# Eight-core two-layer network on Trainium2: the last experts with weights as resting operand, in one block with the recurrence, and square roots on ScalarE

## The chip, the cores and the metric

One Trainium2 chip, 8 cores, one launch. The metric is the time on the device in microseconds (us) of the slowest core. The cores don't talk to each other: each computes one of two sequences through the layers and at the end its own block of 128 of that sequence's 512 tokens.

## What is computed

Four stages, each followed by `x = layernorm(x + stage(x))` over the 256 features:

```python
x = _layernorm(x + L0_attn(x))   # A: attention, 16 heads of 16
x = _layernorm(x + L0_ffn(x))    # B: attention, 16 heads of 128, then M: 4 experts, GELU, top 2
x = _layernorm(x + L1_attn(x))   # C: a selective recurrence over 16 states
x = _layernorm(x + L1_ffn(x))    # D: 8 experts, top 2
```

The last one, which is called D here, is

```python
probs = softmax(x @ Wr); topk_w, topk_idx = top_k(probs, 2); topk_w /= sum(topk_w)
for i in range(8):
    w_i = sum(topk_w * (topk_idx == i))
    output += w_i * ((silu(x @ Wg[i]) * (x @ Wu[i])) @ Wd[i])
```

with 256 inner features (`F`), in float32. All eight experts are computed for all 128 tokens; the weights of the experts that were not chosen are zero.

## The kernel before

It is written by hand, engine by engine. Each stage is one or two `nc.Block()`s. Inside a block every engine runs its own list of instructions in the order of the code and waits on named counters (`sem`); between two blocks all engines meet. Tiles named `bank[n]` are the eight banks of PSUM. Stage A is one block, B one, M one, C one and D one.

**Layernorm.** VectorE takes mean and variance of a tile of 128 tokens (`norm_stats`), adds epsilon (`norm_var`, or `norm_vars_twice`, which makes two variances at once), and later subtracts and scales (`norm_apply`, L147, in two halves of two tiles each). Between the two GpSimd raises the variance to the power -0.5 (`pool_rstd`, L156; `pool_rstd_twice`, L161). This happens at the end of A (L161, two halves), of B (L156, two halves), of M (L161, two halves), of C and of D (L156, one tile each). In A, B and M the normalised tiles go to TensorE, which turns them (L175 in A and B) or moves them with a matmul against a shifted identity (L1157, `moves`, M). At the end of C the tile is written to `res` (L1692), turned by TensorE (L1474) and copied to `xT` (L1695), from which D starts.

**Fill.** `keep_busy(pe, dst, n)` (L168) issues n matmuls whose result nobody reads.

**D.** TensorE computes the router's logits (L1764, `xT` rests and 8 columns move), then for each expert e:

- `ups(e)` (L1774): the tokens `xT` rest in the array, the 512 columns of the gate and up weights move; the result has tokens on the partitions. Two calls, each of two passes of 512 columns, as a float32 matmul is issued here as two records each of weight load and matmul.
- ScalarE applies silu to the gate half (L1819), VectorE multiplies it by the up half and by the token's routing weight (L1841) into `d_hid`.
- `turn(e)` (L1783): TensorE turns `d_hid` in two pieces, ScalarE copies it out to `d_hidT` (L1813).
- `downs(e)` (L1790): `d_hidT` rests, the 256 columns of the down weights move; all eight experts add up in one PSUM bank.

TensorE's order is `ups(e)`, `turn(e-2)`, `downs(e-3)`. VectorE meanwhile computes the routing weights (a chain of 17 small operations from L1010 to L1042) ahead of its first L1841. After the last `downs` VectorE adds the residual (L1844), and the layernorm and the store follow (L1849, L1756). The expert weights `d_up` and `d_dn` are loaded during C.

Of the kernel before, what the change touches and what calls it, by code (L numbers as in the profile page):

```python
# [5 lines left out]
ALU = mybir.AluOpType  # L6
ACT = mybir.ActivationFunctionType
# [10 lines left out]
P = 128  # L18
# [46 lines left out]
def build_program(nc, a, out):  # L65
    top = ExitStack()
    with top:
# [18 lines left out]
        power = sb("power", [P, 2, NT])  # L86
# [13 lines left out]
        rstd = sb("rstd", [P, NT])  # L100
# [40 lines left out]
        def norm_apply(v, own, first, src, dst, ready=None, by=None):  # L141
            by = rstd if by is None else by
# [16 lines left out]
        def pool_rstd_twice(pool, n, tiles):  # L159
            pool.wait_ge(sem("var_twice"), 2 * n)  # L160
            pool.tensor_tensor(twice[:, :, tiles], twice[:, :, tiles], power[:, :, tiles],  # L161
                               ALU.pow).then_inc(sem("rstd_ready"), 1)
# [68 lines left out]
        with lay:  # L231
# [48 lines left out]
            with nc.Block() as blk:  # L280
# [153 lines left out]
                def _(act):  # L434
# [62 lines left out]
                    act.wait_ge(sem("a_late"), 144)  # L497
                    evac_act(act, 0, sem("a_turn2"), ln1w, ln1b)
# [77 lines left out]
                def _(pool):  # L576
                    pool.memset(one[:, :], 1.0).then_inc(sem("a_zeroed"), 1)
                    pool.memset(power[:, :, :], -0.5).then_inc(sem("a_zeroed"), 1)
# [14 lines left out]
                    for n in range(2):  # L593
                        pool_rstd_twice(pool, n + 1, half(n))
# [6 lines left out]
        with lay:  # L601
# [24 lines left out]
            with nc.Block() as blk:  # L626
# [174 lines left out]
                def _(act):  # L801
# [75 lines left out]
                    out_head(B_H - 1)  # L877
                    evac_act(act, 1, sem("b_turn2"), ln2w, ln2b)
# [66 lines left out]
                def _(pool):  # L945
# [52 lines left out]
                    pool_rstd(pool, 1, half(0))  # L998
                    pool_rstd(pool, 2, half(1))
# [48 lines left out]
        with lay:  # L1048
# [17 lines left out]
            with nc.Block() as blk:  # L1066
# [96 lines left out]
                def _(act):  # L1163
# [39 lines left out]
                    gelu(7)  # L1203
                    act.wait_ge(sem("c_win"), 16)
# [4 lines left out]
                    ins.then_inc(sem("m_moves"), 1)  # L1209

# [62 lines left out]
                def _(pool):  # L1273
# [8 lines left out]
                    pool_rstd_twice(pool, 3, half(0))  # L1282
                    pool_rstd_twice(pool, 4, half(1))
# [9 lines left out]
        with lay:  # L1293
# [18 lines left out]
            hs = [sb(f"c_hs{u}", [P, KI, P], ctx=lay) for u in range(3)]  # L1312

# [21 lines left out]
            with nc.Block() as blk:  # L1335
                @blk.sync
                def _(sp):
# [7 lines left out]
                    for e in range(MOE_D):  # L1345
                        sp.dma_start(d_up[:, e], a["d_wup"][e]).then_inc(sem("d_up"), 16)
                        sp.dma_start(d_dn[:, e], a["d_wdn"][e]).then_inc(sem("d_dn"), 16)

                @blk.tensor
                def _(pe):  # L1350
# [125 lines left out]
                    keep_busy(pe, bank[3], 4)  # L1476

                @blk.scalar
                def _(act):
# [94 lines left out]
                    for n in range(1, NS):  # L1574
# [6 lines left out]
                        if NS // 2 <= n < NS // 2 + KI:  # L1581
                            m = n - NS // 2
                            act.activation(dx[:, m * P:(m + 1) * P], xc[:, m, LAST], ACT.Copy,
                                           scale=cols[:, DP, m:m + 1]).then_inc(sem("c_dx"), 1)

                @blk.vector
                def _(v):
# [93 lines left out]
                    for n in range(2):  # L1681
# [10 lines left out]
                    v.tensor_scalar(res[:, NT - 1, :], pre[:, 0, :], mv[:, 0, 0:1], rstd[:, 0:1],  # L1692
# [3 lines left out]
                                  ).then_inc(sem("d_x"), 1)  # L1696

                @blk.gpsimd
                def _(pool):
# [40 lines left out]
                    pool_rstd(pool, 3, slice(0, 1))  # L1740


        lay = ExitStack()
        with lay:
            gate = [sb(f"d_gate{i}", [P, F], ctx=lay) for i in range(2)]
            hid = [sb(f"d_hid{i}", [P, F], ctx=lay) for i in range(2)]
            hidT = [sb(f"d_hidT{i}", [P, KF * P], ctx=lay) for i in range(2)]
            done = sb("d_done", [P, D], ctx=lay)
            total = sb("d_total", [P, D], ctx=lay)
            up, turned, down = bank[0:3], bank[3:5], bank[5]  # L1750

            with nc.Block() as blk:  # L1752
                @blk.sync
                def _(sp):
                    sp.wait_ge(sem("d_normed"), 1)
                    sp.dma_start(out, done[:, :]).then_inc(sem("stored"), 16)  # L1756
                    sp.wait_ge(sem("stored"), 16)

                @blk.tensor
                def _(pe):  # L1760
                    pe.wait_ge(sem("d_small"), 16)
                    pe.wait_ge(sem("d_x"), 1)
                    for kt in range(KD):
                        ins = pe.matmul(bank[7][:, 0:MOE_D], xT[:, kt, 0:P], d_wr[:, kt, :],  # L1764
                                        start=(kt == 0), stop=(kt == KD - 1))
                    ins.then_inc(sem("d_logits"), 1)
                    pe.wait_ge(sem("d_up"), 16 * MOE_D)
                    pe.wait_ge(sem("d_dn"), 16 * MOE_D)

                    def ups(e):  # L1770
                        if e >= 3:
                            pe.wait_ge(sem("d_hid"), e - 2)
                        for kt in range(KD):
                            ins = pe.matmul(up[e % 3][:, :], xT[:, kt, 0:P], d_up[:, e, kt, :],  # L1774
                                            start=(kt == 0), stop=(kt == KD - 1))
                        ins.then_inc(sem("d_ups"), 1)
# [10 lines left out]
                    def downs(e):  # L1787
                        pe.wait_ge(sem("d_hidT"), e + 1)
                        for kt in range(KF):
                            ins = pe.matmul(down[:, 0:D], hidT[e % 2][:, kt * P:(kt + 1) * P], d_dn[:, e, kt, :],  # L1790
                                            start=(e == 0 and kt == 0), stop=(e == MOE_D - 1 and kt == KF - 1))
                        ins.then_inc(sem("d_downs"), 1)

                    for e in range(MOE_D + 3):
                        if e < MOE_D:
                            ups(e)
                        if 2 <= e < MOE_D + 2:
                            turn(e - 2)
                        if e >= 3:
                            downs(e - 3)  # L1800

                @blk.scalar
                def _(act):
                    act.wait_ge(sem("d_shifted"), 1)
                    p = probs8[:, 0:1, :]
                    act.activation(p, p, ACT.Exp).then_inc(sem("d_exp"), 1)
                    act.preload_act_table_set(SILU)

                    def copy(e):
                        act.wait_ge(sem("d_turned"), e + 1)  # L1810
                        if e >= 2:
                            act.wait_ge(sem("d_downs"), e - 1)
                        act.activation(hidT[e % 2][:, :], turned[e % 2][:, 0:KF * P], ACT.Copy).then_inc(sem("d_hidT"), 1)  # L1813

                    for e in range(MOE_D):
                        act.wait_ge(sem("d_ups"), e + 1)
                        if e >= 2:
                            act.wait_ge(sem("d_hid"), e - 1)
                        act.activation(gate[e % 2][:, :], up[e % 3][:, 0:F], ACT.Silu).then_inc(sem("d_gate"), 1)  # L1819
                        if e >= 2:  # L1820
                            copy(e - 2)
                    copy(MOE_D - 2)
                    copy(MOE_D - 1)

                @blk.vector
                def _(v):
                    own = owned.on(v)
                    route_shift(v, own, "d_", 1, MOE_D, bank[7][:, 0:MOE_D].unsqueeze(1))
                    route_top(v, own, "d_", 1, MOE_D)

                    own.mark(v.tensor_tensor(row1[:, 0:1], top8[:, 0, 0:1], top8[:, 0, 1:2], ALU.add))
                    own.sync()
                    own.mark(v.reciprocal(row2[:, 0:1], row1[:, 0:1]))
                    own.sync()
                    own.mark(v.tensor_scalar(wts[:, 0, :], top8[:, 0, 0:2], row2[:, 0:1], None, ALU.mult))
                    route_combine(v, own, "d_", 1, MOE_D)
                    for e in range(MOE_D):
                        v.wait_ge(sem("d_gate"), e + 1)
                        if e >= 2:
                            v.wait_ge(sem("d_turned"), e - 1)  # L1840
# [117 lines left out]
```

## Time and profile before

| | |
|---|---|
| time before, median of 3 runs | 465.67 us (464.93 to 466.26) |
| the profiled execution: time, span of its slowest core (core 3) | 465.85 us, 464.1 us |
| spans of the eight cores | 457.7 to 464.1 us |
| busy share of the span, core 3 | PE 92%, VectorE 63%, ScalarE 64%, GpSimd 43% |
| stage D, from the first logits matmul to the last add | 436.4 to 459.5 us |

Times in the rows are microseconds from the start of the span of the core. "PE" is TensorE's matmul, "PEld" its weight load, "DVE" VectorE, "ACT" ScalarE, "POOL" GpSimd. A form such as `128*128 128x512` is the resting operand and then the moving one.

### The profile page before, as it was taken

The numbers are of one execution on the slowest core, as the hardware profiler recorded it, in microseconds if no ns is written. First come the engines' busy times: TensorE is split into PE (matmuls) and PEld (weight loads), VectorE is DVE, ScalarE is ACT, GpSimd is POOL, SyncE is SP. The second block draws the span as 40 slices with busy tenths as digits, with TensorE's granted clock in tenths as the row PEclk, the third lists the DMA queues.
The fourth block names the chain that finished last, engine by engine and source line by source line (L and its number), as shares of the span: only waits on it lengthen the run. The fifth ranks groups of instructions, "written<-read, shape, count | busy, mean of one in ns | idle before, by whom it ended". The sixth has DMA issues, their size and how long they took to land. (4 is left out here: it accounts for less than half of the span.)

```text
span 464.1 us, 7743 instructions; the slowest of 8 cores (457.7 to 464.1 us)
## 1 busy us (share of the span) xinstructions
PE 426.3 (92%) x2570; PEld 308.2 (66%) x2570; DVE 292.7 (63%) x765; ACT 297.7 (64%) x697; POOL 200.6 (43%) x189
## 2 busy tenths in 40 slices
PE   3989898898898999999999899999989898899996
PEld 1556556575676878788787787769765465655454
DVE  0475657647885866858677220457757889998422
ACT  1576675821568898998998753067436999994121
POOL 2000000032977777788687310113410799995000
PEclk9998898999998999999999999999999999999999
DMA  7900000013043212113100000060010297000000
GB/s 190 266 3 1 2 0 2 1 31 85 25 125 127 47 44 69 47 24 91 45 1 1 2 1 0 1 179 20 1 48 0 90 286 262 0 1 1 0 3 11
DMA packets 15916, 24.76 MB, mean 53 GB/s; under 512 B 4431, under 2 KB 8419, under 8 KB 15620
## 3 DMA queue, kind: packets, MB, share of 16 engines
q1 hardware_dynamic: 15876, 24.26, 18.3%
q8 instruction: 21, 0.34, 0.3%
q14 instruction: 19, 0.16, 0.1%
HBM read 24.11 MB, written 0.14 MB: 52 GB/s over the span
## 5 line engine op out<-in xcount | busy, mean ns | idle before, releaser
L920 DVE CUSTOM_DVE_ANT_0 psum<-psum,b_future 128x128 f32<-128x128 f32 (+1 forms) x64 | 32.0, 499 | 49.3 <-PE psum L704 48.2
L961 POOL TENSOR_TENSOR b_qk_l<-b_qk,b_qk_h 128x512 fp32r<-128x512 f32 x32 | 40.7, 1285 | 20.3 <-ACT b_qk_h L829 19.5
L898 DVE SCALAR_TENSOR_TENSOR b_part<-psum,b_bqk,b_rope 64x512 f32<-64x512 f32 x64 | 48.0, 750 | 2.3
L844 ACT ACTIVATE b_pr<-psum,b_nmax 128x128 f32<-128x128 f32 (+1 forms) x64 | 33.9, 530 | 19.8 <-DVE b_nmax L920 19.7
L1543 ACT ACTIVATE c_decays<-c_reach,c_nega 128x512 f32<-128x512 f32 x64 | 43.7, 714 | 1.7 <-DVE c_hs L1665 0.2
L953 POOL TENSOR_TENSOR b_qk<-b_part 128x512 f32<-128x512 f32 x32 | 41.0, 1293 | 8.2 <-DVE b_part L898 8.1
L1422 PEld LDWEIGHTS psum<-ident,c_scaled 128*128 128x128 f32 x256 | 27.4, 141 | 21.0 <-POOL c_scaled L1714 14.0
L543 DVE TENSOR_REDUCE a_nmax<-psum 128x2 f32<-128x256 f32 (+3 forms) x32 | 26.3, 822 | 21.6 <-PE psum L359 21.2
L1422 PE MATMUL psum<-ident,c_scaled 128*128 128x128 f32 x256 | 35.0, 279 | 4.9 <-POOL c_scaled L1714 2.5
L483 ACT ACTIVATE a_pr<-psum,a_nmax 128x128 f32<-128x128 f32 (+3 forms) x64 | 33.1, 524 | 5.9 <-DVE a_nmax L543 5.4
L849 ACT ACTIVATE b_pr<-b_pr,b_rsum 128x128 f32<-128x128 f32 (+1 forms) x64 | 35.8, 559 | 0.0
L588 POOL TENSOR_TENSOR b_wqk_l<-b_wqk,b_wqk_h 128x512 fp32r<-128x512 f32 x2 | 2.5, 1267 | 74.8 <-ACT b_wqk_h L494 74.8
L1656 DVE SCALAR_TENSOR_TENSOR c_decays<-c_decays,psum 128x384 f32<-128x384 f32 x64 | 33.9, 530 | 1.4 <-PE psum L1422 1.4
L744 PE MATMUL psum<-b_wo,b_attT 128*128 128x256 f32 x128 | 29.6, 380 | 1.2 <-ACT b_attT L822 1.2
L1714 POOL TENSOR_SCALAR c_scaled<-c_duT,c_bT 128x512 f32<-128x512 f32 x45 | 30.5, 697 | 0.0
L1665 DVE TENSOR_TENSOR_SCAN c_hs<-c_decays,c_h,psum 128x128 f32<-128x128 f32 x64 | 30.4, 476 | 0.0
L368 PE MATMUL psum<-ident,a_pr 128*128 128x128 f32 x160 | 26.1, 298 | 4.6 <-DVE a_prT L550 4.5
L168 PE MATMUL psum<-ident_bf 128*128 128x512 bf16 x112 | 27.3, 379 | 2.1 <-DVE pre L567 1.7
L712 PE MATMUL psum<-ident,b_pr 128*128 128x128 f32 x160 | 28.7, 279 | 0.0
L670 PE MATMUL psum<-xh,b_wqk_h 128*128 128x512 f32 x64 | 25.9, 405 | 2.9 <-DVE b_part L898 1.7
L702 PE MATMUL psum<-b_qk_h 128*128 128x128 f32 (+1 forms) x64 | 25.4, 396 | 2.3 <-POOL b_qk_l L961 2.0
L744 PEld LDWEIGHTS psum<-b_wo,b_attT 128*128 128x128 f32 x128 | 23.7, 190 | 4.3 <-issue 1.4
(256 smaller groups left out, 1138.1 us busy)
## 6 DMA issues: line engine op xcount, KB each, us to landing
b_wqk<-in_b_wqk SPq DMA_DIRECT2D x16, 256.0 KB, 3.1
d_up<-in_d_wup SPq DMA_DIRECT2D x8, 512.0 KB, 14.0
b_wv<-in_b_wv SPq DMA_DIRECT2D x8, 256.0 KB, 2.8
b_wo<-in_b_wo SPq DMA_DIRECT2D x1, 2048.0 KB, 12.2
d_dn<-in_d_wdn SPq DMA_DIRECT2D x8, 256.0 KB, 14.2
a_wqkv<-in_a_wqkv SPq DMA_DIRECT2D x4, 384.0 KB, 5.8
b_rope<-in_b_rope SPq DMA_DIRECT2D x1, 1024.0 KB, 8.7
m_up<-in_m_wup SPq DMA_DIRECT2D x4, 256.0 KB, 3.1
```

The costliest lines, as they stand in the source:

```text
L483: act.activation(pr[s % 6][:, 0:w], sc_of(u, n)[:, 0:w], ACT.Exp, bias=nmax[:, s:s + 1], scale=1.0, accum_out=ssum[:, s:s + 1]).then_inc(s ...
L744: ins = pe.matmul(op[t][:, 0:D], attT[:, h, t * P:(t + 1) * P], wo[:, h, :], start=(h == 0), stop=(h == B_H - 1))
L844: act.activation(pr[s % (LAG + 1)][:, 0:w], sc[s % 2][:, 0:w], ACT.Exp, bias=nmax[:, s:s + 1], scale=-1.0, accum_out=ssum[:, s:s + 1]).the ...
L849: act.activation(p, p, ACT.Copy, scale=rsum[:, s - 1:s]).then_inc(sem("b_pr"), 1)
L898: ins = v.scalar_tensor_tensor(out=t[lo:lo + half_p, 1, :], in0=xb_of(h, c)[hi:hi + half_p, :], scalar=bqk[lo:lo + half_p, c, 1, h:h + 1], ...
L920: v.tensor_tensor_reduce(out=x, in0=x, in1=future[:, S - w:S], scale=1.0, scalar=-LEAST, op0=ALU.add, op1=ALU.min, accum_out=nmax[:, s:s + ...
L953: pool.tensor_tensor(qk[c][:, :], part[c][:, 0, :], part[c][:, 1, :], ALU.add).then_inc(sem("b_qk"), 1)
L961: pool.tensor_tensor(qk_l[h % 2][c][:, :], qk[c][:, :], qk_h[h % 2][c][:, :].bitcast(F32), ALU.subtract).then_inc(sem("b_qk_lo"), 1)
L1422: ins = pe.transpose(driven(q)[:, j * P:(j + 1) * P], scaled[n % 2][:, j, m * P:(m + 1) * P], ident[:, :])
L1543: act.activation(decayed(q)[:, :], reach[:, m, :], ACT.Exp, scale=nega[:, m, n:n + 1]).then_inc(sem("c_da"), 1)
L1656: v.scalar_tensor_tensor(out=e, in0=e, scalar=1.0, in1=driven(q)[:, 0:PAST], op0=ALU.mult, op1=ALU.mult, accum_out=h0[:, q:q + 1]).then_in ...
L1714: pool.tensor_scalar(scaled[n % 2][:, j, :], duT[:, j, :], bT[:, j, n:n + 1], 0.0, ALU.mult, ALU.add).then_inc(sem("c_scaled_pool"), 1)
```

## The change

Three things are changed. The inverse square roots move from GpSimd to ScalarE, as `exp(-0.5 * ln(x))` in place, with a counter between the two. The blocks of C and D become one, with two fill matmuls instead of four between them and the waits for the expert weights ahead of the logits. In D the first layer's weights rest and the tokens move, so that the result comes out with the inner features on the partitions: nothing is turned or copied, the product goes straight to `d_hidT`, and since a token is now a column there, the routing weight is applied to the output of the second layer, added up by VectorE over the experts.

```diff
-        def pool_rstd(pool, n, tiles):
-            pool.wait_ge(sem("var_ready"), n)
-            pool.tensor_tensor(rstd[:, tiles], var_eps[:, tiles], power[:, 0, tiles],
-                               ALU.pow).then_inc(sem("rstd_ready"), 1)
+        def root(act, x, n):
+            act.activation(x, x, ACT.Ln).then_inc(sem("rstd_log"), 1)
+            act.wait_ge(sem("rstd_log"), n)
+            act.activation(x, x, ACT.Exp, scale=-0.5).then_inc(sem("rstd_ready"), 1)
+        def act_rstd(act, n, of, tiles):
+            act.wait_ge(sem("var_ready"), n)
+            root(act, var_eps[:, tiles], of)
+        def act_rstd_twice(act, n, of, tiles):
+            act.wait_ge(sem("var_twice"), 2 * n)
+            root(act, twice[:, :, tiles], of)
...
                     gelu(7)
+                    act.preload_act_table_set(EXP_LN)
                     act.wait_ge(sem("c_win"), 16)
...
-                    keep_busy(pe, bank[3], 4)
+                    keep_busy(pe, bank[3], 2)
...
                     def ups(e):
-                        for kt in range(KD):
-                            ins = pe.matmul(up[e % 3][:, :], xT[:, kt, 0:P], d_up[:, e, kt, :],
-                                            start=(kt == 0), stop=(kt == KD - 1))
+                        for c in range(2 * KF):
+                            for kt in range(KD):
+                                ins = pe.matmul(up[e % 3][:, c * P:(c + 1) * P], d_up[:, e, kt, c * P:(c + 1) * P],
+                                                xT[:, kt, 0:P], start=(kt == 0), stop=(kt == KD - 1))
                         ins.then_inc(sem("d_ups"), 1)
-                    def turn(e):
-                        pe.wait_ge(sem("d_hid"), e + 1)
-                        if e >= 2:
-                            pe.wait_ge(sem("d_hidT"), e - 1)
-                        for kt in range(KF):
-                            ins = pe.transpose(turned[e % 2][:, kt * P:(kt + 1) * P], hid[e % 2][:, kt * P:(kt + 1) * P],
-                                               ident[:, :])
-                        ins.then_inc(sem("d_turned"), 1)
                     def downs(e):
-                        pe.wait_ge(sem("d_hidT"), e + 1)
+                        pe.wait_ge(sem("d_hid"), e + 1)
+                        if e >= 2:
+                            pe.wait_ge(sem("d_summed"), e - 1)
                         for kt in range(KF):
-                            ins = pe.matmul(down[:, 0:D], hidT[e % 2][:, kt * P:(kt + 1) * P], d_dn[:, e, kt, :],
-                                            start=(e == 0 and kt == 0), stop=(e == MOE_D - 1 and kt == KF - 1))
+                            ins = pe.matmul(down[e % 2][:, 0:D], hidT[e % 3][:, kt * P:(kt + 1) * P], d_dn[:, e, kt, :],
+                                            start=(kt == 0), stop=(kt == KF - 1))
...
+                    act.preload_act_table_set(EXP_LN)
+                    act_rstd(act, 4, 8, slice(0, 1))
...
+                    def hidden(e):
+                        v.wait_ge(sem("d_gate"), e + 1)
+                        if e >= 3:
+                            v.wait_ge(sem("d_downs"), e - 2)
+                        v.tensor_tensor(hidT[e % 3][:, :], up[e % 3][:, KF * P:2 * KF * P], gate[e % 2][:, :],
+                                        ALU.mult).then_inc(sem("d_hid"), 1)
+                    def weigh_in(e):
+                        v.wait_ge(sem("d_downs"), e + 1)
+                        if e:
+                            v.wait_ge(sem("d_summed"), e)
+                        v.scalar_tensor_tensor(out=total[:, :], in0=down[e % 2][:, 0:D], scalar=comb[:, 0, e:e + 1],
+                                               in1=total[:, :] if e else res[:, NT - 1, :],
+                                               op0=ALU.mult, op1=ALU.add).then_inc(sem("d_summed"), 1)
+                    for e in range(MOE_D + 2):
+                        if e < MOE_D:
+                            hidden(e)
+                        if e >= 2:
+                            weigh_in(e - 2)
```

The other roots stand where their `var_ready` or `var_twice` is due in ScalarE's list: in A and B right ahead of the copy out of the turned tiles (`evac_act`), in M at the block's end.

On TensorE, at the seam of C and D and in D, the kernel before has these rows (L1474 turns the end of C, L168 is the fill, L1764 the logits, L1774 `ups`, L1783 `turn`, L1790 `downs`):

```order
L1474 MATMUL psum<-ident,res 128x128 x2
L168 MATMUL psum<-ident_bf 128x512 x4
L1335 UNCONDITIONAL_BRANCH
L1759 UNCONDITIONAL_BRANCH
L1764 MATMUL psum<-d_wr,scratch 128x8 x2
L1774 MATMUL psum<-d_up,scratch 128x512 x6
L1783 MATMUL psum<-ident,d_hid 128x128 x2
L1774 MATMUL psum<-d_up,scratch 128x512 x2
L1783 MATMUL psum<-ident,d_hid 128x128 x2
L1790 MATMUL psum<-d_dn,d_hidT 128x256 x2
```

and the changed kernel these (L1486, L170, L1496, L1505 and L1514 are the same steps):

```order
L1486 MATMUL psum<-ident,res 128x128 x2
L170 MATMUL psum<-ident_bf 128x512 x2
L1496 MATMUL psum<-d_wr,scratch 128x8 x2
L1505 MATMUL psum<-scratch,d_up 128x128 x24
L1514 MATMUL psum<-d_dn,d_hidT 128x256 x2
L1505 MATMUL psum<-scratch,d_up 128x128 x8
L1514 MATMUL psum<-d_dn,d_hidT 128x256 x2
```

The branches between C and D and the turning are gone; an expert has eight calls of 128 moving columns instead of two of 512 and two turns, and each of the eight loads other weights.

On ScalarE, at the end of A, the kernel before has (L494 and L496 prepare weights of B, L183 and L187 take the turned tiles)

```order
L494 ACTIVATE b_wqk_h<-b_wqk 128x512 x2
L496 ACTIVATE b_wv_h<-b_wv 128x512
L183 ACTIVATE scratch<-psum,ln1b,ln1w 128x512
L187 ACTIVATE xh<-scratch 128x512
L280 UNCONDITIONAL_BRANCH
```

and the changed kernel

```order
L496 ACTIVATE b_wqk_h<-b_wqk 128x512 x2
L498 ACTIVATE b_wv_h<-b_wv 128x512
L154 ACTIVATE twice<-twice 128x2x2
L156 ACTIVATE twice<-twice 128x2x2
L154 ACTIVATE twice<-twice 128x2x2
L156 ACTIVATE twice<-twice 128x2x2
L185 ACTIVATE scratch<-psum,ln1b,ln1w 128x512
```

Four small operations stand between the weights' preparation and the copy of the turned tiles.

On ScalarE, at the end of D, the changed kernel has

```order
L1636 ACT_TABLE_LOAD
L1641 ACTIVATE d_gate<-psum 128x256 x8
L1642 ACT_TABLE_LOAD
L154 ACTIVATE var_eps<-var_eps 128x1
L156 ACTIVATE var_eps<-var_eps 128x1
```

where before there were eight gates and eight copies (L1819, L1813) and no table load behind them.

## Rows read from the trace of the kernel before

**Rows 1.** The page, the span of core 3 in 40 slices: granted clock in tenths

```profile
PEclk9998898999998999999999999999999999999999
```

**Rows 2.** The view of the cores: span and mean granted clock

```profile
core 0: 457.7 us, clock 0.998
...
core 3: 464.1 us, clock 0.985
```

**Rows 3.** Timeline of core 3, end of C to VectorE's first product of D

```profile
434.18 0.41 DVE L1692 TENSOR_SCALAR res<-pre,mv,rstd 128x256 f32<-128x256 f32 x1 [0.67 <-POOL rstd L156]
...
434.92 1.03 PE L168 MATMUL psum<-ident_bf 128*128 128x512 bf16 x4
435.12 0.42 DVE L1695 COPY scratch<-psum 128x256 f32<-128x256 f32 x1 [0.53 <-PE psum L1474]
...
436.37 0.52 PEld L1764 LDWEIGHTS psum<-d_wr,scratch 128*128 128x128 f32 x4 [0.91 <-issue]
...
437.42 0.21 ACT L1806 ACTIVATE probs<-probs 128x8 f32<-128x8 f32 x1 [13.86 <-DVE probs L1012]
...
437.66 0.16 DVE L1018 TENSOR_REDUCE row<-probs 128x1 f32<-128x8 f32 x1 [0.27 <-ACT probs L1806]
...
440.14 0.48 DVE L1841 SCALAR_TENSOR_TENSOR d_hid<-psum,comb,d_gate 128x256 f32<-128x256 f32 x1
```

**Rows 4.** Timeline of core 3 in D, PE, and DVE's last add

```profile
436.83 5.40 PE L1774 MATMUL psum<-d_up,scratch 128*128 128x512 f32 x12
...
445.09 1.88 PE L1774 MATMUL psum<-d_up,scratch 128*128 128x512 f32 x4
...
446.81 0.38 PE L1783 MATMUL psum<-ident,d_hid 128*128 128x128 f32 x2
...
447.02 1.03 PE L1790 MATMUL psum<-d_dn,d_hidT 128*128 128x256 f32 x4
...
447.89 1.88 PE L1774 MATMUL psum<-d_up,scratch 128*128 128x512 f32 x4
...
457.60 1.89 PE L1790 MATMUL psum<-d_dn,d_hidT 128*128 128x256 f32 x8
...
459.52 0.42 DVE L1844 TENSOR_TENSOR d_total<-psum,res 128x256 f32<-128x256 f32 x1 [3.22 <-PE psum L1790]
```

**Rows 5.** Groups of D by line and form: busy us, mean ns, idle before

```profile
L1841 DVE SCALAR_TENSOR_TENSOR d_hid<-psum,comb,d_gate 128x256 f32<-128x256 f32 x8 | 3.9, 484 | 12.3 <-ACT d_gate L1819 12.3
L1819 ACT ACTIVATE d_gate<-psum 128x256 f32<-128x256 f32 x8 | 3.1, 383 | 12.4 <-PE psum L1774 12.4
...
L1807 ACT ACT_TABLE_LOAD x1 | 1.3, 1283 | 0.0
```

**Rows 6.** The matmuls of L1157: durations in ns, least, median, most

```profile
L1157 PE MATMUL psum<-m_moves,pre x40: 275/275/348, 337.9 to 342.3; 128*128 128x128 f32 x40
```

**Rows 7.** Timeline of core 3, L1157 whole, and its last six

```profile
337.92 4.70 PE L1157 MATMUL psum<-m_moves,pre 128*128 128x128 f32 x40 [0.55 <-DVE pre L147]
338.67 0.73 DVE L147 TENSOR_SCALAR pre<-m_acc,mv,twice 128x256 f32<-128x256 f32 x2 [0.58 <-POOL twice L161]
...
341.79 0.83 PE L1157 MATMUL psum<-m_moves,pre 128*128 128x128 f32 x6
```

**Rows 8.** Timeline of core 3 in M, two weight loads in a stream

```profile
332.90 0.19 PEld L1132 LDWEIGHTS psum<-m_dn_h,m_hid_h 128*128 128x128 f32 x1
...
333.02 0.19 PEld L1133 LDWEIGHTS psum<-m_dn_l,m_hid_h 128*128 128x128 f32 x1
```

**Rows 9.** Timeline of core 3, second half of the layernorm, ends of A and B

```profile
107.46 0.73 DVE L147 TENSOR_SCALAR scratch<-pre,mv,twice 128x256 f32<-128x256 f32 x2 [0.59 <-POOL twice L161]
...
301.50 0.74 DVE L147 TENSOR_SCALAR scratch<-pre,mv,rstd 128x256 f32<-128x256 f32 x2 [0.27 <-POOL rstd L156]
```

**Rows 10.** Stretches of core 3: PE, PEld, DVE, ACT, POOL busy, clock, DMA, GB/s

```profile
139.90:143.30 3.40, 1.78 (x10) 1.30 (x9) 2.71 (x9) 3.01 (x10) 1.16 (x2) 1.00 0.99 336
143.30:146.70 3.40, 3.40 (x14) 3.01 (x13) 0.79 (x4) 2.86 (x8) 3.40 (x6) 0.50 0.04 12
```

More of the change, by code:

```diff
@@ L497, in _ @@
                     act.wait_ge(sem("a_late"), 144)
+                    for n in range(2):
+                        act_rstd_twice(act, n + 1, n + 1, half(n))
                     evac_act(act, 0, sem("a_turn2"), ln1w, ln1b)
@@ L592, in _ @@
                                        ALU.subtract).then_inc(sem("b_wv_lo"), 1)
-                    for n in range(2):
-                        pool_rstd_twice(pool, n + 1, half(n))
         LAG = 3
@@ L877, in _ @@
                     out_head(B_H - 1)
+                    for n in range(2):
+                        act_rstd(act, n + 1, n + 3, half(n))
                     evac_act(act, 1, sem("b_turn2"), ln2w, ln2b)
@@ L1209, in _ @@
                     ins.then_inc(sem("m_moves"), 1)
+                    for n in range(2):
+                        act_rstd_twice(act, n + 3, n + 5, half(n))
                 @blk.vector
@@ L1312, in build_program @@
             hs = [sb(f"c_hs{u}", [P, KI, P], ctx=lay) for u in range(3)]
+            gate = [sb(f"d_gate{i}", [P, KF * P], ctx=lay) for i in range(2)]
+            hidT = [sb(f"d_hidT{i}", [P, KF * P], ctx=lay) for i in range(3)]
+            done = sb("d_done", [P, D], ctx=lay)
+            total = sb("d_total", [P, D], ctx=lay)
+            up, down = bank[0:3], bank[4:6]
             yacc, bb = bank[0], bank[1]
@@ L1475, in _, with ups, downs @@
                     ins.then_inc(sem("c_turn2"), 1)
-                    keep_busy(pe, bank[3], 4)
+                    keep_busy(pe, bank[3], 2)
+                    pe.wait_ge(sem("d_small"), 16)
+                    pe.wait_ge(sem("d_up"), 16 * MOE_D)
+                    pe.wait_ge(sem("d_dn"), 16 * MOE_D)
+                    pe.wait_ge(sem("d_x"), 1)
+                    for kt in range(KD):
+                        ins = pe.matmul(bank[7][:, 0:MOE_D], xT[:, kt, 0:P], d_wr[:, kt, :],
+                                        start=(kt == 0), stop=(kt == KD - 1))
+                    ins.then_inc(sem("d_logits"), 1)
+                    def ups(e):
+                        if e >= 3:
+                            pe.wait_ge(sem("d_hid"), e - 2)
+                        for c in range(2 * KF):
+                            for kt in range(KD):
+                                ins = pe.matmul(up[e % 3][:, c * P:(c + 1) * P], d_up[:, e, kt, c * P:(c + 1) * P],
+                                                xT[:, kt, 0:P], start=(kt == 0), stop=(kt == KD - 1))
+                        ins.then_inc(sem("d_ups"), 1)
+                    def downs(e):
+                        pe.wait_ge(sem("d_hid"), e + 1)
+                        if e >= 2:
+                            pe.wait_ge(sem("d_summed"), e - 1)
+                        for kt in range(KF):
+                            ins = pe.matmul(down[e % 2][:, 0:D], hidT[e % 3][:, kt * P:(kt + 1) * P], d_dn[:, e, kt, :],
+                                            start=(kt == 0), stop=(kt == KF - 1))
+                        ins.then_inc(sem("d_downs"), 1)
+                    for e in range(MOE_D + 2):
+                        if e < MOE_D:
+                            ups(e)
+                        if e >= 2:
+                            downs(e - 2)
                 @blk.scalar
```

134 lines of the change are left out of this document (34 added, 100 removed).

## The prediction

> **What bounds the kernel now.** I read the cores first. The slowest, core 3, takes 464.1 us at a mean clock of 0.985, core 0 takes 457.7 us at 0.998 [rows 2]. In the slices of core 3 the granted clock is below 9 tenths four times, all in the first third [rows 1]. So the slowest core is the one whose TensorE fell to its lower level most often: 6.4 us for four falls, 1.6 us each. The change touches nothing before the end of A, but it shifts all that follows; I come back to this with the rivals.
>
> Then the stretches that the change touches, in the timeline. At the ends of A and B, VectorE stands still for 0.59 and 0.27 us in the middle of the layernorm, waiting for GpSimd's root [rows 9]. At the end of M it waits 0.58 us too, but there TensorE has forty matmuls of L1157 queued, which run from 337.92 to 342.62 while that wait ends at 338.67 [rows 7]. At the end of C VectorE waits 0.67 us for the root, copies until 435.54, and TensorE starts D only at 436.37 [rows 3]. In D TensorE is the bound: an expert takes 2.80 us (445.09 to 447.89), made of 1.72 us for four passes of 512 columns (445.09 to 446.81), 0.21 us for two turns (446.81 to 447.02) and 0.87 us for four passes of 256 columns [rows 4]. ScalarE and VectorE need 0.38 and 0.48 us per expert for gate and product and wait 12 us in D [rows 5].
>
> **The change part by part.**
>
> *Roots.* On GpSimd VectorE lost 0.67 us at a single tile [rows 3]. ScalarE's operation on 128x8 takes 0.21 us (437.42 to 437.63), and VectorE goes on 0.03 us later [rows 3]. No row shows a logarithm of this size followed by its exponential; I take two of 0.21 us and three handovers of 0.03 us, 0.51 us. Bounds: a longer own handover could make it 0.67, no gain; two operations without any handover would be 0.42. At C's end and at D's end it saves 0.16 us each.
>
> At A's end the two tiles of the first half cover part of it: variance to scale is 0.51 us, the two scalings take 0.73 us, so the whole 0.59 us goes; at B's end the 0.27 us go likewise [rows 9]. TensorE's turns wait for these tiles, so both shift all that follows: 0.6 and 0.3 us. At M's end the gain is nothing: TensorE works through L1157's queue, and it starts with the first tile, whose root is long there. It would be 0.58 us if that queue were shorter than the wait. The new table load ahead of the copies of `c_win` is 1.28 us [rows 5]; ScalarE, GpSimd and TensorE need these weights only in C, which starts after 342.62 [rows 7], so it is hidden.
>
> *Seam of C and D.* Before: copy ends 435.54, first weight load of the logits 436.37, 0.83 us for the end of the fill (434.92 + 1.03 = 435.95), the meeting of the engines and the branches [rows 3]. After: the root brings the copy's end to 435.38, and TensorE should follow it by 0.06 us (an estimate, twice the 0.03 us of VectorE behind ScalarE). Two fills end about 0.43 us earlier than four, at 435.36 with the root's gain, so they do not hold it up. 435.44 against 436.37: 0.93 us, of which 0.16 are the root's. The waits for `d_up` and `d_dn` moved ahead of the logits cost nothing, as these loads ended during C.
>
> *First layer of an expert.* Before, 32 passes of 512 columns at 0.43 us, 13.76 us in all. After, 128 passes of 128 columns, each with its own weight load. The trace has the same form in L1157: float32, 128*128 resting, 128 moving, new load at each. Its last six take 0.83 us; less the 0.275 us of the last one [rows 6], five steps of 0.111 us [rows 7]; over all forty it is (4.70 - 0.275) / 39 = 0.113 us, with whatever waits are in it. The other neighbour is M's stream, where a load is issued each 0.12 us (332.90 to 333.02), although 256 columns move there [rows 8]. I take 0.111, for the form is the same: 14.2 us, 0.45 us more than before. Ends: 0.107 us, a quarter of 0.43 (13.7 us), and 0.12 us (15.4 us).
>
> The weight load is what could speak against the change, as there are four times as many. The row gives 0.111 us for load and matmul together [rows 7]. The Trainium skill (TensorE: Matmul & The Clock Gate, LDWEIGHTS) puts a load at its columns over 1.2 GHz, 107 ns for 128; by that the first layers would be 13.7 us and the end 0.5 us earlier than I say.
>
> *Turning.* Eight times 0.21 us of turns go, 1.7 us, and with them the wait at the end of D: from the first `ups` at 436.83 to 459.49 are 22.66 us [rows 4], while 13.76 + 1.7 + 32 x 0.216 (the 1.89 us of eight less the 1.03 us of four, over four) = 6.9, and 0.16 for the last one's way out, are 22.5. After: 14.2 + 6.9 + 0.16 = 21.3. That is 1.4 us less. It holds if TensorE never waits. The first product is 3.77 us behind the logits' load, as before (440.14 - 436.37), for the routing stands ahead of it; by then TensorE is in the second of the three experts that it issues ahead of any `downs`, 5.3 us. The last product: gate and product are 0.9 us behind `ups(7)`, while `downs(5)` and `downs(6)` take 1.7 us. VectorE's work per expert is 0.48 for the product and 0.48 for the weighted sum, 1 us of 2.6. ScalarE's last table load, 1.28 us, starts right behind the last gate, while TensorE has over 2 us and VectorE 1.3 us ahead of the variance.
>
> *End.* The last add becomes a weighted one, 0.42 to 0.48 us (0.06 more), and the root saves 0.16: 0.1 us.
>
> Sum: 0.6 + 0.3 + 0.9 + 1.4 + 0.1 = 3.3 us. The profiled execution took 465.85 us, 0.18 above the median of the runs; from the median it gives 462.4 us.
>
> **The rivals.**
>
> *The clock's falls land elsewhere.* One of the four is in the first part of B, behind a stretch in which TensorE worked 1.78 of 3.4 us: the clock is 1.00 there and 0.50 in the next [rows 10]. B now starts 0.6 us earlier, and whether such a stretch is followed by the lower level (1.2 instead of 2.4 GHz) is decided anew. For it: core 0 has the same program and no fall [rows 2]. Against: falls in A are untouched. One fall more on the slowest core adds 1.6 us, 464.0; one fewer gives at most the same, 460.8, and likely less, as other cores then are the slowest: 461.2.
>
> *Loads at M's pace.* 0.12 us a pass makes D 1.2 us longer than I say, 463.6. Rows 8 speak for it, rows 7 against.
>
> *Loads that aren't hidden, the slower side.* Each load is recorded with 0.19 us [rows 8]. Were it to stand ahead of its matmul rather than beside the one before, 128 would take 24.3 us, 10.1 more than I say: 472.5 us. The point from which it decides is (14.2 + 3.3) / 128 = 0.137 us a pass. Against it speaks L1157, where the same record does not keep the pace from being 0.111.
>
> *The seam isn't the branches.* If TensorE takes as long to the logits in one block (the wait for the copy and a fresh start), 0.7 us are lost again: 463.1.
>
> **How the numbers follow.** Chances: forecast 0.50; fewer falls 0.13; one more 0.12; M's pace 0.10; the seam 0.11; serial loads 0.04. The likeliest is 462.4. The range leaves out the serial loads and the far ends: 460.9 to 464.2. About 0.3%, 1.4 us, is what a measurement here can tell from no change; faster means below 464.3. All cases but the serial loads and part of the fall more lie there: faster 0.88, same 0.08, slower 0.04.
>
> **What would show it.** The expert's period should fall from 2.80 to about 2.65 us, with `ups` at 1.78 us for sixteen passes and `downs` right behind; no idle time of TensorE in D. The first load of the logits should be under 0.1 us behind the copy's end. VectorE should wait about 0.5 us for the single roots, not at all at A's and B's halves, and M's end should be unchanged in length. It would be wrong by a pace above 0.12 us, by a wait of `ups(3)` for the first product, or by a core with a fifth fall.

## The result, and the profile after

The changed kernel takes 462.02 us (median of 10 runs, nine of them 460.5 to 463.9) against 465.68 us of the kernel before (median of 10, nine of them 464.8 to 466.3). The medians are 3.7 us apart. The ratio, which goes with the means of the nine (462.18 and 465.48 us), is 0.9929, with a 95% interval of 0.9908 to 0.9950: 3.3 us less, 2.3 to 4.3. Forecast were 462.4 us and 3.3 us less. The profiled execution took 461.48 us.

Granted clock in tenths, from the page of the slowest core, now core 4, against [rows 1]:

```profile
PEclk9998898999999999999999999999999999999999
```

Three falls are left where there were four. The cores, against [rows 2]:

```profile
core 0: 456.2 us, clock 0.991
...
core 4: 459.7 us, clock 0.989
```

Core 0 has got a lower clock (0.991, where it had 0.998), the slowest core a better one (0.989 for 0.985). That is the first hint that part of the gain is not the change's own.

The end of C and the start of D, timeline of core 4, against [rows 3]:

```profile
431.13 0.15 DVE L119 TENSOR_SCALAR var_eps<-mv 128x1 f32<-128x1 f32 x1
431.31 0.20 ACT L154 ACTIVATE var_eps<-var_eps 128x1 f32<-128x1 f32 x1 [9.99 <-DVE var_eps L119]
431.55 0.20 ACT L156 ACTIVATE var_eps<-var_eps 128x1 f32<-128x1 f32 x1
431.79 0.41 DVE L1751 TENSOR_SCALAR res<-pre,mv,var_eps 128x256 f32<-128x256 f32 x1 [0.51 <-ACT var_eps L156]
...
432.53 0.59 PE L170 MATMUL psum<-ident_bf 128*128 128x512 bf16 x2
432.73 0.42 DVE L1754 COPY scratch<-psum 128x256 f32<-128x256 f32 x1 [0.53 <-PE psum L1486]
433.27 0.52 PEld L1496 LDWEIGHTS psum<-d_wr,scratch 128*128 128x128 f32 x4 [0.64 <-issue]
433.30 0.58 PE L1496 MATMUL psum<-d_wr,scratch 128*128 128x8 f32 x4 [0.18 <-DVE scratch L1754]
...
433.74 5.60 PE L1505 MATMUL psum<-scratch,d_up 128*128 128x128 f32 x48
```

Logarithm and exponential take 0.20 us each, and VectorE waits 0.51 us. That it is what was forecast to the hundredth is in part luck: the two operations are 0.02 us shorter than taken, the handovers together as much longer. From the end of the copy (433.15) to the first load of the logits are 0.12 us, where 0.83 were. The fill ends at 433.12, so it holds nothing up.

D itself, timeline of core 4, against [rows 4]. The period of an expert is now 2.65 us (440.04 to 442.69):

```profile
440.04 1.95 PE L1505 MATMUL psum<-scratch,d_up 128*128 128x128 f32 x16
441.83 1.03 PE L1514 MATMUL psum<-d_dn,d_hidT 128*128 128x256 f32 x4
442.69 1.95 PE L1505 MATMUL psum<-scratch,d_up 128*128 128x128 f32 x16
...
452.43 2.80 PE L1514 MATMUL psum<-d_dn,d_hidT 128*128 128x256 f32 x12
453.03 1.28 ACT L1642 ACT_TABLE_LOAD   x1
455.27 0.48 DVE L1778 SCALAR_TENSOR_TENSOR d_total<-psum,comb,d_total 128x256 f32<-128x256 f32 x1 [0.42 <-PE psum L1514]
...
457.12 0.41 DVE L1791 TENSOR_SCALAR d_done<-d_total,mv,var_eps 128x256 f32<-128x256 f32 x1 [0.51 <-ACT var_eps L156]
```

Behind the logits no matmul row of TensorE in D has idle time before it, and the table load ends 2.15 us before the variance.

The ends of A, B and M, timeline of core 4, against [rows 7, 9]:

```profile
106.00 1.38 DVE L145 TENSOR_SCALAR scratch<-pre,mv,twice 128x256 f32<-128x256 f32 x4
...
298.63 1.38 DVE L145 TENSOR_SCALAR scratch<-pre,mv,var_eps 128x256 f32<-128x256 f32 x4
...
335.13 1.38 DVE L145 TENSOR_SCALAR pre<-m_acc,mv,twice 128x256 f32<-128x256 f32 x4
...
335.68 4.70 PE L1159 MATMUL psum<-m_moves,pre 128*128 128x128 f32 x40 [0.56 <-DVE pre L145]
```

Four scalings stand in one row where two and two stood with a wait between them; at M's end the forty matmuls take 4.70 us as before.

To separate what the change does from what the clock does, I measure each core from the start of the last variance of a stage (the last DVE row of L121 or L130 before, of L119 or L128 after) to that of the next. us:

```
                    before           changed
A to B, no fall     193.15-193.23    192.62-192.63
A to B, one fall    194.31-194.43    193.37-193.55 (one core 194.67)
  cores with it     2, 3, 4          0, 1, 3, 5, 6, 7
B to M               36.84-36.87      36.51-36.55
M to C               96.07-96.10      96.07-96.10
C to D               27.30-27.33      25.33-25.34
variance to d_done    0.82-0.83        0.66
```

Every stretch but the first is the same on all cores within 0.04 us. The fixed gain is 0.57 + 0.33 + 0 + 1.97 + 0.16 = 3.03 us. The profiled executions differ by 4.37 us. The other 1.3 are the clock's: core 3 of before had a fall in B (194.35 us) and core 4 now has none (0.57 of 1.73 us are the root's, 1.16 the clock's), and its A ends at 105.93 for 106.07.

In several comparisons below some cores ran for long stretches at a granted clock of 0.81; there only stretches of cores without it are compared, and a whole time that holds such stretches says nothing of the edit.

### The profile page after: what moved, and what is told of

The parts are those of the page before. It is cut to its first block and busy times, and to the rows that moved or that the text cites. A ratio compares the mean times of both kernels' runs of the same rounds, so it can differ in the third digit from the quotient of the medians.

```text
span 459.7 us, 7897 instructions; the slowest of 8 cores (455.0 to 459.7 us)
## 1 busy us (share of the span) xinstructions
PE 423.3 (92%) x2648; PEld 313.3 (68%) x2648; DVE 295.5 (64%) x772; ACT 301.1 (66%) x707; POOL 193.9 (42%) x180
## 5 line engine op out<-in xcount | busy, mean ns | idle before, releaser
L170 PE MATMUL psum<-ident_bf 128*128 128x512 bf16 x110 | 26.9, 379 | 2.1 <-DVE pre L571 1.7
```

## The experiments

Each is an edit of the changed kernel.

**All roots back on GpSimd, the rest kept.**

```diff
-                    for n in range(2):
-                        act_rstd_twice(act, n + 1, n + 1, half(n))
...
+                    for n in range(2):
+                        pool_rstd_twice(pool, n + 1, half(n))
```

> The changed kernel with all roots back on GpSimd (power -0.5, in place). My theory: each part of the change has its own price, and the roots' is 0.57 us at A's end, 0.33 at B's end, 0 at M's end and 0.16 at each of the last two. So from A's last variance to B's last variance 193.2 us on cores without a fall of the clock there (192.6 in the changed kernel), B to M 36.9 (36.5), M to C 96.1 (96.1), C's to D's last variance 25.5 (25.3), and the wait behind the last variance 0.67 (0.51); together 1.2 us over the changed kernel, 463.2 us. Rival: the gain is the clock's falls landing elsewhere; then the stretches without a fall are as in the changed kernel, and the time is 462.0, or anywhere within 1.6 us of it.

Measured: A to B 193.3 us without a fall, B to M 36.87, M to C 96.08, C to D 25.50 on four cores. All four stretches are as expected within 0.1 us, which refutes the rival that had them stay as in the changed kernel, and the wait at C's end (core 4) is the 0.67 us of before:

```profile
434.47 0.41 DVE L1756 TENSOR_SCALAR res<-pre,mv,var_eps 128x256 f32<-128x256 f32 x1 [0.67 <-POOL var_eps L161]
```

The whole time missed: 466.02 us, ratio 0.9999 (0.9981 to 1.0016), where 463.2 us were expected. Cores 4 to 7 needed 26.6 to 28.1 us for C to D. Stretches of core 4 in D (start and end; length, PE, PEld, DVE, ACT, POOL busy; clock, DMA share, GB/s):

```profile
448.00:452.00 4.00, 4.00 (x26) 3.72 (x25) 1.33 (x3) 0.56 (x2) 0.00 (x0) 0.81 0.01 4
452.00:456.00 4.00, 4.00 (x28) 3.84 (x28) 1.39 (x3) 0.38 (x1) 0.00 (x0) 0.81 0.00 0
```

A third level beside 1.00 and 0.50 lengthens D on one die, so that the whole time tells nothing of the roots. It came in D here and with two blocks, and not in the two kernels after that, which ran in the same comparison; why stays open.

**C and D in two blocks again, the experts as changed.**

```diff
-                    keep_busy(pe, bank[3], 2)
...
+                    keep_busy(pe, bank[3], 4)
...
+            with nc.Block() as blk:
```

> The changed kernel with C and D as two blocks again and four fill matmuls between them; all else as changed. My theory: only the seam goes back, from 0.12 us between the end of the copy and the first weight load of the logits to 0.83, so 0.7 us more between the last variances of C and D (26.0 instead of 25.3), every other stretch the same, 462.7 us in all. Rival: the branches are not what the seam costs, and the first load stays under 0.3 us behind the copy; then 25.3 to 25.5.

Measured: 464.39 us, ratio 0.9974 (0.9961 to 0.9987), 1.7 us above what was expected, with cores 4 to 7 again at 0.81 in D. On cores 0 to 3, C to D took 26.15 to 26.18 us: 0.81 more than 25.34. Timeline of core 0:

```profile
430.81 1.03 PE L170 MATMUL psum<-ident_bf 128*128 128x512 bf16 x4
431.01 0.42 DVE L1705 COPY scratch<-psum 128x256 f32<-128x256 f32 x1 [0.53 <-PE psum L1482]
432.36 0.52 PEld L1765 LDWEIGHTS psum<-d_wr,scratch 128*128 128x128 f32 x4 [1.02 <-issue]
```

Copy's end to load is 0.93 us where one block needs 0.12; the fill ends at 431.84, 0.52 us ahead of the load. So the meeting of the engines and the branches is the price (0.7 us were expected), which refutes the rival that the seam is something else.

**The tokens rest again and the hidden rows are turned, in one block.**

```diff
-                        for c in range(2 * KF):
...
+                        for kt in range(KD):
+                            ins = pe.matmul(up[e % 3][:, :], xT[:, kt, 0:P], d_up[:, e, kt, :],
```

> The changed kernel with D's experts computed as before: tokens rest, product weighted by the routing, turned and copied, one block and ScalarE's roots kept. My theory: an expert takes 2.80 us again instead of 2.65, and D from the logits' first load to VectorE's last add takes 23.15 us instead of 22.0, so 26.4 us between the last variances of C and D instead of 25.3, 463.1 us. Rival: the turning was hidden and the gain in D is the joined block's; then 25.3 to 25.5 between the variances.

Measured: C to D 26.43 to 26.45 us on all cores, 1.10 more than the changed kernel, and an expert takes 2.80 us again; 462.62 us, ratio 0.9949 (0.9934 to 0.9963). The swap of operands, with the turns and copies that it saves, is worth 1.1 us. The rival that D's gain is the joined block's is refuted.

**Half of the moving columns.** Only 64 of the 128 tokens go through the first layer; the other half of its result is not computed.

```diff
-                                ins = pe.matmul(up[e % 3][:, c * P:(c + 1) * P], d_up[:, e, kt, c * P:(c + 1) * P],
-                                                xT[:, kt, 0:P], start=(kt == 0), stop=(kt == KD - 1))
+                                ins = pe.matmul(up[e % 3][:, c * P:c * P + P // 2], d_up[:, e, kt, c * P:(c + 1) * P],
+                                                xT[:, kt, 0:P // 2], start=(kt == 0), stop=(kt == KD - 1))
```

> The changed kernel, but only the first 64 of the 128 tokens move through the first layer of D's experts, so that half of its result is left out: the same 128 weight loads, half the columns. It tells what sets the pace of 0.112 us a pass. If the weight load does (my theory, since M's 256-column matmuls at the upper clock also go at 0.12 us), the pace stays at 0.107 to 0.112 us and D stays at 22 us from the logits to the last add. If the moving columns do, the pace halves to about 0.06 us and D is bound by other work: at most 0.056 x 128 = 7.2 us shorter, and no less than 5 us shorter.

Measured in one execution: C to D 25.33 to 25.34 us, nothing less. Timeline of core 4:

```profile
433.47 5.55 PE L1505 MATMUL psum<-scratch,d_up 128*128 128x64 f32 x48
```

Against 5.60 us for 128 columns in the timeline of the changed kernel. That is 0.112 and 0.113 us a pass, and the logits there, with 8 moving columns, take 0.11 us a pass too (433.30 to 433.74 for four). The moving columns cost nothing. What is left is the load, or a fixed price of each load and matmul. Stage A of the changed kernel speaks against a fixed price; its passes load 32 columns each, and 128 move. Timeline of core 0:

```profile
76.15 1.08 PE L385 MATMUL psum<-a_prT,a_val 128*32 128x128 f32 x32
```

Less 0.27 us for the last one, that is 0.026 us a pass. So the load of 128 columns sets the pace in D. Strictly, A shows only that issuing does not: its passes go to four parts of the array in turn, and no run changes the load alone.

**M's roots alone on GpSimd.**

```diff
-                    for n in range(2):
-                        act_rstd_twice(act, n + 3, n + 5, half(n))
...
+                    pool_rstd_twice(pool, 3, half(0))
+                    pool_rstd_twice(pool, 4, half(1))
```

> The changed kernel with only the roots at M's end back on GpSimd (and without ScalarE's table load ahead of the copies of c_win). My theory: nothing changes, because TensorE has forty matmuls to work through from the first tile on: VectorE waits about 0.6 us in its scaling again, but M's to C's last variance stays 96.1 us. Rival: the root is on the path there too, and the stretch is 96.6 us.

ScalarE's table load ahead of the copies of `c_win` is left out too. Measured on cores 2 to 7: B to M 36.51 to 36.55, M to C 96.07 to 96.10 us. Timeline of core 4:

```profile
333.81 4.70 PE L1170 MATMUL psum<-m_moves,pre 128*128 128x128 f32 x40 [0.56 <-DVE pre L146]
334.57 0.73 DVE L146 TENSOR_SCALAR pre<-m_acc,mv,twice 128x256 f32<-128x256 f32 x2 [0.58 <-POOL twice L166]
```

VectorE waits 0.58 us again, and the matmuls still take 4.70: the wait is off the path, and so is the table load.

**Where the clock falls in B.** In the changed kernel six cores have a new fall at B's second head. Stretches of core 0 of the changed kernel:

```profile
118.60:122.00 3.40, 1.63 (x9) 1.11 (x8) 2.92 (x9) 2.51 (x7) 3.04 (x3) 1.00 0.01 2
122.00:125.40 3.40, 2.69 (x10) 2.11 (x10) 3.18 (x7) 2.81 (x8) 2.17 (x3) 0.74 0.00 0
125.40:128.80 3.40, 3.40 (x18) 2.96 (x17) 1.24 (x4) 1.71 (x6) 2.29 (x2) 0.76 0.56 118
```

TensorE works 1.63 us of 3.4 and is then granted less. That can't be the whole cause, for the kernel before has the same stretch on all eight cores, and none falls there; its three falls in B are in the third head [rows 10]. Core 0 of the kernel before:

```profile
118.60:122.00 3.40, 1.62 (x10) 1.17 (x8) 2.80 (x8) 2.55 (x6) 2.88 (x3) 1.00 0.01 2
122.00:125.40 3.40, 2.46 (x14) 1.81 (x12) 3.26 (x8) 3.20 (x9) 2.19 (x3) 1.00 0.00 0
```

With all roots back on GpSimd none of the four cores at full level there falls at the second head either. So the falls at this place came with the roots at A's end, which start B 0.57 us sooner; how that brings them on stays open. Ten filling products go there:

```diff
                         h, i = s // NT, s % NT
+                        if s == NT:
+                            keep_busy(pe, ob, 7)
                         scores(s)
+                        if s == NT:
+                            keep_busy(pe, ob, 3)
```

> The changed kernel with ten fill matmuls more, in B, where TensorE waits for GpSimd at the second head (seven ahead of its first scores, three behind them). My theory: the fall of the clock in the first part of B follows the stretch in which TensorE works 1.6 of 3.4 us; with it filled, no core falls there, so A's to B's last variance is 192.6 to 192.9 us on every core instead of 192.6 to 194.7, and the whole is about 1 us faster than the changed kernel, 461.0 us. Rival: the fills delay the scores behind them, or other cores trip the die's lower clock (0.81) more often; then every core is at 193.0 or more and the whole is not faster.

Measured: A to B 192.62 to 192.70 us on all six cores at full level, no fall in B, and the products are not on the path. Whether they bring the 0.81 more often can't be told, as all eleven executions of the kernel before beside it had it too.

The changed kernel beside it:

> The changed kernel unaltered, as the reference on the same chip as the three that follow. My theory: the stretches without a fall of the clock are those of its first profile to 0.05 us (A's to B's last variance 192.6, B to M 36.5, M to C 96.1, C to D 25.3), whatever the chip, and the whole time is 461 to 463 us, with the rest set by how often the slowest core's clock falls. Rival: the 3.3 us of the first measurement were partly one chip's; then the ratio to the kernel before is above 0.995.

Measured: B to M, M to C and C to D as expected; A to B 193.3 to 194.7 us on seven cores, 192.63 on one. The three executions without 0.81 took 460.9, 463.4 and 464.2 us, where 461 to 463 were expected. The kernel before had none without it, so the rival that part of the 3.3 us is one chip's has the stretches against it, and no ratio tests it.

Both once more on another chip:

> The changed kernel once more, beside the next two on one chip. Clock theory (the fall of TensorE's granted clock at the start of stage B, met by some cores and not by others, is what is left above the fixed stretches): A to B 192.6 us on cores with no fall there and 193.3 to 194.7 on cores with one; B to M 36.5, M to C 96.1, C to D 25.3 on every core; 462.0 us in all, ratio 0.993. Rival (the granted clock falls at random and no place in the program draws it): the fall in B on a different set of cores of each execution, and as often at any other place of A to B.

Measured: C to D 25.34 us and B to M 36.51 as expected; of the six cores without 0.81 in B five have the fall (193.37 to 194.70). Every execution held 0.81, so the 462.0 us were not tested.

> Ten filling products around the scores with which the second head of stage B begins, where TensorE otherwise works 1.6 us of 3.4. Clock theory: no fall there on any core, A to B 192.6 to 192.7 us on all eight, every other stretch as in the changed kernel, and 0.3 to 1.0 us less in all than the changed kernel beside it, so 461.0 to 461.7. Rival: falls at random, no gain (462.0), or the ten products of 0.2 us lie on the path and add up to 1.5 us (463.5).

Measured in its profiled execution, 461.2 us: seven cores at 192.65 to 192.69. Stretches of core 0:

```profile
118.60:122.00 3.40, 3.17 (x16) 2.28 (x15) 2.71 (x8) 1.13 (x6) 3.40 (x3) 1.00 0.00 0
122.00:125.40 3.40, 3.13 (x16) 1.81 (x15) 2.56 (x6) 2.78 (x7) 2.70 (x4) 1.00 0.01 2
```

Together: 18 of 22 cores of the changed kernel have a fall in B, all at the second head; with the filling 1 of 14, and none there. That one is core 1 here, 193.80 us, and its fall is in the third head:

```profile
135.60:139.00 3.40, 1.79 (x11) 1.31 (x10) 3.20 (x12) 2.90 (x9) 1.16 (x2) 0.96 0.48 84
139.00:142.40 3.40, 3.40 (x13) 2.80 (x12) 0.00 (x0) 2.28 (x7) 3.40 (x5) 0.54 0.00 0
```

The three whole executions of the filled kernel with no core at 0.81 took 460.7, 461.2 and 461.2 us, within those of the changed kernel and below its median. That it beats it is likely from the stretches, and not measured by a ratio.

**Filling A too.** Two products at the first three turns of each of A's later groups:

```diff
                             scores(u)
+                        if at < 3 and 0 < g < A_GROUPS:
+                            pe.wait_ge(sem("a_xb_out"), sums_turn(g - 1))
+                            keep_busy(pe, xb, 2)
```

> As the kernel with fills in B, and six more fill matmuls at each change of the group of heads in A, where TensorE waits for the copy of the turned probabilities (2.2 of 3.4 us at work, ahead of the falls that cores with the longest A have there three times, 1.6 us each). My theory: these falls go too, A's last variance is near 100.5 us on all cores instead of 100.1 to 106, and the slowest core ends about 4 us earlier than in the changed kernel, 458 us. Rival: the fills stand in TensorE's queue ahead of turns that others wait for, 0.3 us a piece and 2 to 3 us in all, and the gain is taken back: 460 to 462 us.

Measured: none of A's three repeated falls on any core, and A's last variance at 101.8 to 103.7 us, where the changed kernel has 99.4 to 105.9 in its three profiled executions. But three of the four cores at full level in B fell there (A to B 193.8 us), in the third head. Every execution held 0.81, so the 458 us were not tested.

> The fillings of stage B, five more where TensorE waits 1.3 us for VectorE's parts in B's third head, and in stage A two at the first two turns of each group but the first. Clock theory: no fall in A (start of the last variance at 101 to 102 us on all cores, where the changed kernel shows 100.4 to 105.9) and none in B (192.7), so that the slowest core ends 2 to 3 us sooner: 458.5 to 460.0 us. Rival 1: the fills only move the falls to the next thin stretch (the start at 103 to 105 us, or A to B at 193.8): 461 to 462. Rival 2: the fills lie on the path of A: the start at 103 us on all cores with no falls, 460.5 to 461.5.

Measured, with the filling of A at the first two turns only: A's end at 100.5 to 103.3 us, no repeated fall. Core 0, where the changed kernel's core 4 (third row) is granted 0.50 in the next stretch (fourth row), has TensorE full (first two):

```profile
71.40:74.80 3.40, 3.40 (x49) 2.54 (x47) 1.80 (x5) 1.81 (x7) 0.00 (x0) 1.00 0.01 2
74.80:78.20 3.40, 3.40 (x52) 2.27 (x50) 1.81 (x5) 2.84 (x12) 0.00 (x0) 1.00 0.00 0
```

```profile
71.40:74.80 3.40, 2.20 (x19) 1.26 (x17) 3.40 (x6) 2.53 (x7) 0.00 (x0) 1.00 0.00 0
74.80:78.20 3.40, 3.40 (x34) 2.62 (x34) 0.86 (x2) 2.15 (x9) 0.00 (x0) 0.50 0.01 2
```

B was longer than expected: 196.3 us on the one core that had neither 0.81 nor a fall in A. The last run, with B's fillings only, shows why:

```diff
+                        if s == 2 * NT + 1:
+                            pe.wait_ge(sem("b_out"), 1)
+                            keep_busy(pe, ob, 5)
```

> Ten filling products around B's second head, and five more in its third, ahead of the projections for which TensorE waits 1.3 us for VectorE (there one core of the last run but one still showed a fall, behind a stretch with 1.79 us of work in 3.4). Clock theory: no fall in B on any undisturbed core, A to B 192.6 to 192.8 us on all, never 193.4 or more; every other stretch as in the changed kernel; where the comparison is undisturbed, 461.0 us in all, ratio 0.990. Rival: the five lie on the path (A to B 193.5 or more with no fall at the third head), or the fall only moves to the next thin stretch of B.

Measured: A to B 196.56 to 197.47 us on all cores, a miss of 3.9 us; 465.65 us for the profiled execution. Timeline and stretches of core 1:

```profile
142.30 2.26 PE L170 MATMUL psum<-ident_bf 128*128 128x512 bf16 x5 [2.85 <-ACT b_attT L831]
```

```profile
139.00:142.40 3.40, 0.55 (x4) 0.35 (x5) 2.13 (x8) 3.01 (x9) 1.71 (x2) 1.00 0.43 153
142.40:145.80 3.40, 3.40 (x9) 1.96 (x9) 0.00 (x0) 0.59 (x3) 2.27 (x4) 0.50 0.02 5
```

The five products write the bank that ScalarE empties into `attT`, and that copy comes late. TensorE waits 2.85 us for it and falls to the lower level right behind: both the wait and the fall are of the filling's making. The rival that the five lie on the path had the half of it, and neither had a fall that the filling brings about.

## Why the prediction was right, and where it missed

*Roots.* Right: 0.57 and 0.33 us at A's and B's ends (0.6 and 0.3 forecast), nothing at M's (shown by M's roots alone on GpSimd), 0.51 for 0.67 us at C's and D's ends. The roots on GpSimd gave all of it back, stretch by stretch. What the prediction did not have is their price in B: with A's roots on ScalarE came the falls at the second head.

*Seam.* 0.87 us (from variance to logits' load 3.01 before, 2.14 after) for 0.93. TensorE follows the copy by 0.12 us, not by the 0.06 taken from VectorE's handovers. Two blocks cost 0.81 us, so the rival that put 0.7 us of the seam elsewhere is refuted.

*First layer.* Mis-sized by 0.2 us. 48 passes take 5.60 us; less the 0.275 us of the last one, these are 47 steps of 0.113 us. Sixteen take 1.79 us (440.04 to 441.83), 0.112 each. So 128 cost 14.4 us, not 14.2. The six rows of L1157 (0.111) were too few; all forty gave 0.113, and I had put the difference down to waits. M's 0.12 and serial loads fell. That the columns don't set this pace is shown by the half columns; that it is the load is the reading left. The Trainium skill (TensorE: Matmul & The Clock Gate, LDWEIGHTS) has 107 ns for such a load; the trace has 112 to 113 ns, 5% more.

*D.* From the logits' load to the end of the last add 23.57 us before (436.37 to 459.94) and 22.48 after (433.27 to 455.75): 1.09 less, where 1.4 less 0.06 were forecast. 0.2 of the missing 0.25 are the pace. The tokens at rest again cost 1.10 and agree.

*The clock's falls.* This step failed. The forecast's case had the falls stay as they were, and the sum counted none. The fixed terms give 3.03 us, 0.3 less than forecast. That the ratio still says 3.3 is luck as far as the interval tells, for it holds both; in the profiled execution the falls gave 1.3 us more. In before, three of the four slowest cores (2, 3 and 4) had a fall in B's third head behind those in A; now the cores with falls like theirs in A (2 and 4) have none in B, and six others have one at B's second head. That is the rival of fewer falls for the profiled execution (461.2 forecast, 461.48 measured), but not for all: the changed kernel's executions spread over 3.4 us, those of before over 1.4. One fall in B costs 0.7 to 1.2 us, and up to 2.1 where the lower level lasts twice as long; 1.6 was a mean over A's and B's. That the thin stretch at the second head is needed for the fall there is shown by the filling. It is not enough: all cores of the kernel before pass through it without one. Which cores fall there goes with where each stands: of the 22 above, all 17 whose last variance of A is at 99.4 to 103.6 us fell, and one of the five at 104.9 to 105.9. It is no rule either: with the tokens at rest again, core 4 had it at 101.3 us and fell in the third head instead. That was only observed; what decides it stays open.

## What to carry to other kernels

Price a chain of small float32 matmuls with a new resting operand each by the load, from a long stream in the trace, and count what the swap of operands saves elsewhere (turns, copies, an order of experts) against it. A block boundary with a waiting TensorE on both sides is worth 0.8 us here, and a 0.5 us wait of another engine is worth something only where TensorE has no queue beside it. Measure a change stretch by stretch on every core: with a stage shifted by 0.6 us the clock fell at other places, and the falls are as large as the terms. Before a thin stretch is blamed for a fall, look for the same stretch where no fall followed. A filling product must write a bank that is already free.

## What the runs showed of the hardware

Passes with 8, 64 and 128 moving columns take the same 0.11 us in float32 with a new load of 128 columns each. Passes with a new load of 32 columns, in four parts of the array in turn, take 0.026 us with 128 columns moving.

The granted clock has a third level, 0.81. C to D takes 30.1 us at it instead of 25.34. The Trainium skill (TensorE: Matmul & The Clock Gate, Seeing it yourself) speaks of a current limit that takes a whole die to 13/16 of the clock, which is 0.8125. The level agrees; the extent does not: in the kernel with B filled core 0 and core 1 were at a mean of 0.873 and 0.867 while cores 2 and 3 of the same die had 0.997 and 0.989.
